# Turning attention probabilities with VectorE and SBUF moves in a gated cross-attention and expert layer

## The chip, the cores and the metric

One Trainium2 chip, one core. The metric is the device time of one execution in microseconds, median of several runs.

## The reference

16 blocks of 128 tokens, width 256. A cross attention with 16 heads of 64 reads a context of 128 rows of width 192 and one null key and value per head; then a router sends every token to one of 8 experts (256 to 1024 to 256, gelu). Cut to what matters:

```python
q = layer_norm(layernorm(x), g_norm) @ Wq;  k, v = split(ctx @ Wkv)   # 16 heads of 64
sim  = (q * s) @ (k * s).T                                            # with a null key ahead of k
attn = softmax(where(mask, sim, -max))
x = x + tanh(g_xattn) * layer_norm((attn @ v) @ Wout, g_out)
h = layernorm(x);  e = argmax(softmax(h @ Wr))
x = x + tanh(g_ffn) * pmax * (gelu(h @ W1[e] + b1[e]) @ W2[e] + b2[e])
```

## The kernel before

It is written engine by engine: each engine has its own program, and semaphores order them. Nothing reorders an engine's instructions, so the order in the text is the order on the chip.

**Attention.** 32 units: 4 groups (g) of 4 blocks, and in each group 8 pairs of heads (hp); n = 8 g + hp. In a unit, TensorE makes the scores of 4 blocks and 2 heads (`score`), VectorE takes the row maxima (`maxima`), ScalarE the exponentials in two halves with q's copy between them, VectorE the denominators, GpSimd multiplies by their reciprocals (`normalise`). The probabilities, eight squares of 128x128, must be turned before they weigh v: `turn_probs(n-1)` on TensorE into the PSUM banks ps_b and ps_c, `take_probs` on VectorE into SBUF, `weigh(n-1)` on TensorE into ps_c. `oT_high` (ScalarE) and `oT_low` (VectorE) split the result into two fp32r parts, and `add_out` adds the product with Wout into ps_acc. TensorE's order in unit n is

```python
score(n); add_out(n - 2); turn_probs(n - 1)
project_q(n + 1); project_k(n + 1); weigh(n - 1)
# the unit's v projections; side(n)
```

VectorE's is `maxima(n)`, a router part (`after_maxima`), `take_probs(n-1)`, the first denominator, `after_first_denominator`, `take_k(n+1)`, `after_keys`, the second denominator, `oT_low(n-1)`, its share of v's copies, `side(n)`. Side tasks use bank ps_a between two q projections: they turn the next group's context and x, make the null scores, turn h2, make the router's logits and counts. The router of group g - 1 runs in parts 0 to 7 between the steps of group g. `add_null` closes a group's output; `take_attention` copies it out of PSUM.

**Expert stage.** Tokens are listed by expert in DRAM. In unit 30 `early_tables` works out which expert and which rows the first five tiles have. SyncE then loads their weights (1 MB twice and a bias) and rows; `tile(i, j)` is `hidden`, `turn_next`, `outputs` on TensorE. The first tiles run beside the last group's router, whose tables (`late_tables`) release the rest. The weights use the SBUF region of the attention's splits, so SyncE waits for the last projections. SyncE's queue carries all these loads and, in the attention stage, the context of groups 2 and 3.

Of the kernel before, what the change touches and what calls it, by code (L numbers as in the profile page):

```python
# [21 lines left out]
P = 128  # L22
# [15 lines left out]
def flamingo_layer(nc, x, ctx_in, mask, g_xattn, g_ffn, g_norm, null_kv, w_q, w_kv, w_out,  # L38
                   g_out, w_r, w_1, b_1, w_2, b_2, out):
    B, N, D = x.shape  # L40
# [13 lines left out]
    SCALE = DH ** -0.5  # L54
    FC = F // P
# [12 lines left out]
    with ExitStack() as ctx:  # L68
# [100 lines left out]
        with ExitStack() as setup:  # L169
            wout_raw = on(setup, "wout_raw", [P, HP, D])  # L170
            wv_raw = on(setup, "wv_raw", [P, 2, INNER])
            nk_prod = on(setup, "nk_prod", [P, KD * H, DH])
            wq_raw = on(setup, "wq_raw", [P, KD, INNER])
            wk_raw = on(setup, "wk_raw", [P, 2, INNER])
        setup_size = HP * D + 2 * INNER + KD * H * DH + KD * INNER + 2 * INNER
        att_cur = sb("att_cur", [P, GT, D])
        stage = sb("stage", [P, GT, ROW])
        h2 = sb("h2", [P, GT, D])
# [3 lines left out]
        assert setup_size <= 2 * GT * D + GT * ROW + KD * GP + 4 * GT * P + 2 * GT * GP  # L182
        probsT = sb("probsT", [P, 2 * GT, P])
# [106 lines left out]
        probs_turned = sem("probs_turned")  # L290
        pT_ready = sem("pT_ready")
# [71 lines left out]
        def v_units(n):  # L363
            g, hp = divmod(n, HP)
            if n < 4:
                return ([(0, 0, b) for b in range(GT)], [(0, 1, 0), (0, 1, 1)], [(0, 1, 2)], [(0, 1, 3)])[n]
            if hp < 4:
                return [(g, 1, hp)]
            return [(g + 1, 0, hp - 4)] if g + 1 < NG else []

        V_UNITS = [u for n in range(UNITS) for u in v_units(n)]
        V_BY_DVE = ((0, 0, 1), (0, 0, 3), (0, 1, 1))
        V_BANKS = {(0, 0, 1): ps_c, (0, 0, 2): first_banks[2], (0, 0, 3): first_banks[3], (0, 1, 1): first_banks[2]}
# [15 lines left out]
        def _(sp):  # L389
# [26 lines left out]
            for g in range(2, NG):  # L416
                sp.wait_ge(side_ps, TASK_OF[g - 2, 1] + 1)
                load_context(g)
# [40 lines left out]
            for j in range(NB):  # L459
                weights(0, j, reused=False)  # L460
                if j == 0:
                    sp.wait_ge(listed, 16 * GT * (NG - 1))
                rows(0, j, reused=False)
# [182 lines left out]
        def _(pe):  # L646
# [89 lines left out]
            def add_out(n):  # L736
                g, hp = divmod(n, HP)
                pe.wait_ge(oT_low_ready, n + 1)
                if n == 0:
                    by_act, by_dve = v_counts((0, 1, 0))  # L740
                    pe.wait_ge(v_by_act, by_act)
                    pe.wait_ge(v_by_dve, len(V_BY_DVE))
# [10 lines left out]
            def turn_probs(n):  # L753
                units = v_units(n)
                if n == 0:
                    by_act, by_dve = v_counts((0, 0, 1))
                    pe.wait_ge(v_by_act, by_act)
                    pe.wait_ge(v_by_dve, by_dve)
                elif units:
                    pe.wait_ge(v_by_act, v_counts(units[0])[0])  # L760
                if n > 0:
                    pe.wait_ge(oT_low_ready, n)
                for half, bank in enumerate((ps_b, ps_c)):
                    pe.wait_ge(probs_ready, 2 * n + half + 1)
                    for j in range(GT):
                        ins = pe.transpose(bank[:, j * P:(j + 1) * P], probs[n % 2][:, half * GT + j, :], ident[:, :])  # L766
                    ins.then_inc(probs_turned, 1)

            def weigh(n):
# [6 lines left out]
                pe.wait_ge(pT_ready, 2 * n + 2)  # L776
                for b in range(GT):
                    for h in range(2):
                        ins = pe.matmul(ps_c[h * DH:(h + 1) * DH, b * P:(b + 1) * P],  # L779
                                        v_sb[:, half, b, at + h * DH:at + (h + 1) * DH], probsT[:, h * GT + b, :],  # L780
# [19 lines left out]
            def turn_h2(bank, k):  # L800
                for b in range(GT):
                    ins = pe.transpose(bank[:, b * P:(b + 1) * P], h2[:, b, k * P:(k + 1) * P], ident[:, :])
# [59 lines left out]
            keep_busy(ident[:, :], 16)  # L862
            pe.wait_ge(rows_in, 16 * N_ROWS)
            pe.transpose(ps_c[:, 0:P], as_rows[:, :], ident[:, :]).then_inc(cols_ps, 1)
            pe.wait_ge(c_in, 32)
            for c in range(2):
                turn_context(first_banks[c], c).then_inc(turned, 1)
            pe.wait_ge(xn_ready, 1)
            for k in range(KD):
                turn_x(first_banks[2 + k], k).then_inc(turned, 1)  # L870
            x_columns = xn_cur[:, 0:2, :].rearrange("p b d -> p (b d)")
            keep_busy(x_columns, 4)
            pe.wait_ge(wk_low, 2)
            project_k(0)
            keep_busy(x_columns, 2)
            pe.wait_ge(wq_low, 2)
            project_q(0)
            pe.wait_ge(wqn_ready, 1)
            null_scores(0, ps_c).then_inc(null_ps, 1)
            pe.wait_ge(mask_ready, 2)  # L880
            pe.wait_ge(pool_made, HEADS_MADE)

            for n in range(UNITS):
                score(n)
# [6 lines left out]
                if n + 1 < UNITS:  # L891
                    pe.wait_ge(q_ready, n + 1)
                    project_q(n + 1)
                    project_k(n + 1)
                if n >= 1:
                    weigh(n - 1)
                if n == 0:
                    pe.wait_ge(wv_low, 2)
                    pe.wait_ge(nsn_ready, 1)
                for unit in v_units(n):  # L900
                    project_v(unit)
                side(n)
                if n % HP == 0 and n > 0:
                    turn_null(n // HP - 1)
            add_out(UNITS - 2)
            turn_probs(UNITS - 1)
            weigh(UNITS - 1)
            turn_null(NG - 1)
            turn_rows(0, 0)
            add_out(UNITS - 1)  # L910
            add_null(NG - 1)


# [33 lines left out]
            tile(0, 0)  # L947
# [36 lines left out]
        def _(act):  # L984
# [98 lines left out]
            for n in range(UNITS):  # L1083
                exponentials(n, 0)
                if n + 1 < UNITS:
                    take_q(n + 1)
                exponentials(n, 1)
                if n >= 1:
                    oT_high(n - 1)
                for unit in v_units(n):  # L1090
                    take_v(unit)
                side(n)
                if n % HP == 0 and n > 0:
                    take_null(n // HP - 1)
            oT_high(UNITS - 1)
# [37 lines left out]
        def _(dve):  # L1133
# [118 lines left out]
            def router(last, part):  # L1252
# [23 lines left out]
                elif part == 4:  # L1276
                    dve.wait_ge(hpow_done, last + 1)
                    for b in range(GT):
                        ins = dve.tensor_scalar(h2[:, b, :], x2[:, b, :], mv_h[:, b, 0:1], rstd_h[:, b:b + 1],
# [38 lines left out]
            def tables(tiles, first_row, n0, n):  # L1318


                tile = iota_s[:, 0:n]
                by_tile = over(tile, 2, E)
                is_of, part = has[:, n0:n0 + n, :], t_a[:, 0:n, :]
# [8 lines left out]

# [326 lines left out]
```

## Time and profile before

| | |
|---|---|
| median of 3 runs | 533.85 us (533.66 to 536.4) |
| profiled execution | 536.6 us, its span 534.5 us |
| TensorE busy | 487.2 us, 91% |
| VectorE busy | 319.0 us, 60% |
| ScalarE, GpSimd busy | 223.6 us, 153.1 us |
| mean granted TensorE clock | 0.959 |
| DMA while the steady tiles run | 332 GB/s |

The units run from 36.9 to 366 us of the span, the expert tiles from 369 us to the end. The busy table gives each engine's share over the whole span, which averages stages with different limits. Idle time of an engine matters only where another waits for its next result; the chain of waits shows that.

### The profile page before, as it was taken

How to read it: one execution, taken by the hardware profiler on the slowest of the kernel's cores; microseconds unless marked ns; L12 is line 12 of the kernel's file. 1: busy time of each engine (PE TensorE's matmuls, PEld its weight loads, DVE VectorE, ACT ScalarE, POOL GpSimd, SP SyncE). 2: the span in 40 equal slices, each digit the busy share in tenths (PEclk: the TensorE clock that was granted, in tenths of full speed). 3: DMA queues.
4: the chain of work that ended last, by engine and by line, in shares of the span. 5: the costliest groups of instructions: out<-in, count | busy, mean ns of one | idle time of the engine just before them, and what ended most of it. 6: DMA issues, size and time to landing. Idle time of an engine off the chain costs nothing.

```text
span 534.5 us, 10433 instructions
## 1 busy us (share of the span) xinstructions
PE 487.2 (91%) x3571; PEld 419.6 (78%) x3571; DVE 319.0 (60%) x902; ACT 223.6 (42%) x840; POOL 153.1 (29%) x158
## 2 busy tenths in 40 slices
PE   5778899999999999999999989768997899999995
PEld 4467678888878887878887778556896799999994
DVE  3778976655797666798666886855654122222222
ACT  2305454545554644545644644522332133322331
POOL 3492641311532314532314331250213011111111
PEclk9759999999999999999999989979989799999998
DMA  7920100000100001000001000057926999999980
GB/s 207 288 82 1 41 2 1 2 0 1 40 2 2 1 2 40 2 1 2 1 2 40 2 1 2 1 208 280 376 92 226 364 365 337 312 355 327 334 284 17
DMA packets 44414, 62.04 MB, mean 116 GB/s; under 512 B 5254, under 2 KB 37449, under 8 KB 44364
## 3 DMA queue, kind: packets, MB, share of 16 engines
q1 hardware_dynamic: 41696, 56.95, 32.2%
q0 software_dynamic: 1728, 4.23, 2.2%
q8 instruction: 28, 0.46, 0.4%
q10 hardware_dynamic: 940, 0.21, 0.2%
q14 instruction: 22, 0.18, 0.1%
HBM read 55.96 MB, written 5.95 MB: 116 GB/s over the span
## 4 chain that ended last, share of the span: by engine, by line
PE 74%; DVE 14%; DMA 4%; issue 3%; SPq 2%; ACT 1%; POOL 0%; DVEq 0%; POOLq 0%
PE ps_acc L748 9%; PE ps_acc L927 7%; PE ps_s L927 6%; PE ps_a L690 6%; PE ps_b L700 6%; PE ps_c L937 6%; PE ps_c L779 5%; PE ps_b L937 5%; PE ps_d L678 5%; PE ps_s L731 5%; DMA wq_raw<-in_L_xattn_Wq_dram 3%; PE ps_b L766 2%; PE ps_c L766 2%; DVE rowmax L1504 2%; PE ps_s L724 2%
## 5 line engine op out<-in xcount | busy, mean ns | idle before, releaser
L1029 ACT ACTIVATE probs<-ps_s,nmax 128x128 f32<-128x128 f32 x256 | 90.5, 366 | 87.4 <-DVE nmax L1508 87.4
L592 POOL TENSOR_TENSOR probs<-probs,recip 128x512 f32<-128x512 f32 x64 | 67.7, 1058 | 203.4 <-DVE recip L1522 203.4
L748 PE MATMUL ps_acc<-wout_split,oT 128*128 128x256 f32 x384 | 56.3, 298 | 7.0 <-DVE oT L1540 4.4
L748 PEld LDWEIGHTS ps_acc<-wout_split,oT 128*128 128x128 f32 x384 | 49.7, 197 | 11.3 <-DVE oT L1540 8.1
L690 PE MATMUL ps_a<-x_split,wq_split 128*128 128x512 f32 x192 | 53.9, 417 | 4.0 <-DVE wq_split L1207 4.0
L620 POOL DMA_INDIRECT out_dram<-y_sb,xs_sb x20 | 19.8, 992 | 131.5 <-DVE y_sb L1572 124.9
L1504 DVE TENSOR_REDUCE rowmax<-ps_s 128x4 f32<-128x512 f32 x64 | 44.0, 687 | 21.7 <-PE ps_s L731 19.8
L1029 ACT ACTIVATION_READ_ACCUMULATOR probs<-ps_s,nmax 128x1 f32 x256 | 52.3, 204 | 0.0
L1106 ACT ACTIVATE hT<-ps_acc,b_cur 128x128 f32<-128x128 f32 x80 | 22.9, 369 | 55.3 <-PE ps_acc L927 46.2
L690 PEld LDWEIGHTS ps_a<-x_split,wq_split 128*128 128x128 f32 x192 | 34.7, 195 | 10.9 <-DVE wq_split L1207 4.9
L678 PE MATMUL ps_d<-ctx_split,wk_split 128*128 128x512 f32 x160 | 42.2, 394 | 0.0
L779 PEld LDWEIGHTS ps_c<-probsT,v_sb 128*64 128x64 f32 x512 | 27.4, 136 | 17.9 <-issue 9.3
L700 PE MATMUL ps_b<-wv_split,ctx_split 128*128 128x512 f32 x140 | 40.0, 415 | 1.5 <-DVE wv_split L1230 1.5
L927 PEld LDWEIGHTS ps_acc<-xsT,w_sb 128*128 128x128 f32 x320 | 39.6, 203 | 1.8 <-issue 1.4
L927 PEld LDWEIGHTS ps_s<-xsT,w_sb 128*128 128x128 f32 x320 | 38.7, 199 | 2.9 <-issue 2.6
L927 PE MATMUL ps_s<-xsT,w_sb 128*128 128x128 f32 x320 | 39.2, 283 | 1.9 <-issue 1.9
L779 PE MATMUL ps_c<-probsT,v_sb 128*64 128x128 f32 x512 | 35.0, 279 | 6.3 <-DVE probsT L1535 6.0
L927 PE MATMUL ps_acc<-xsT,w_sb 128*128 128x128 f32 x320 | 40.0, 286 | 0.7 <-DVE xsT L1484 0.6
L1106 ACT ACTIVATE hT<-ps_s,b_cur 128x128 f32<-128x128 f32 x80 | 22.7, 371 | 41.8 <-PE ps_s L927 37.1
L731 PEld LDWEIGHTS ps_s<-kT,qT 64*128 64x128 f32 x512 | 35.7, 197 | 0.9
L1024 ACT ACTIVATE qT<-ps_a 128x512 f32<-128x512 f32 x32 | 19.2, 599 | 41.2 <-PE ps_a L690 41.2
L1174 DVE COPY kT<-ps_d 128x512 f32<-128x512 f32 x32 | 22.0, 688 | 23.8 <-PE ps_d L678 23.5
(223 smaller groups left out, 854.7 us busy)
## 6 DMA issues: line engine op xcount, KB each, us to landing
w_sb<-in_L_ffn_W_dram SPq DMA_DIRECT2D x40, 1024.0 KB, 8.8
xs_sb<-rows_list SPq DMA_DIRECT2D x21, 130.0 KB, 5.3
b_sb<-in_L_ffn_b_dram SPq DMA_DIRECT2D x20, 128.0 KB, 9.7
x_sb<-in_x_dram SPq DMA_DIRECT2D x4, 512.0 KB, 8.5
ctx_sb<-in_ctx_dram SPq DMA_DIRECT2D x4, 384.0 KB, 4.9
rows_list<-filling SPq DMA_DIRECT2D x9, 130.0 KB
wq_raw<-in_L_xattn_Wq_dram SPq DMA_DIRECT2D x1, 1024.0 KB, 14.2
wout_raw<-in_L_xattn_Wout_dram SPq DMA_DIRECT2D x1, 1024.0 KB, 11.4
```

Of the source, the lines that this page charges most:

```text
L592: pool.tensor_tensor(part, part, over(recip[:, half, :], 2, P), ALU.mult).then_inc(probs_ready, 1)
L678: ins = pe.matmul(ps_d[:, :], wk_split[:, w, hp * P:(hp + 1) * P], ctx_split[:, g % 2, c, :], start=(i == 0), stop=(i == 4))
L690: ins = pe.matmul(ps_a[:, :], wq_split[:, w, k, hp * P:(hp + 1) * P], x_split[:, g % 2, t, k, :], start=(i == 0 and k == 0), stop=(i == 2 ...
L700: ins = pe.matmul(v_bank(unit), ctx_split[:, g % 2, c, b * P:(b + 1) * P], wv_split[:, w, half * GP:(half + 1) * GP], start=(i == 0), stop ...
L731: ins = pe.matmul(ps_s[:, h * GP + b * P:h * GP + (b + 1) * P], qT[p, cols], kT[p, cols], start=False, stop=True, skip_group_check=True)
L748: ins = pe.matmul(ps_acc[:, b * D:(b + 1) * D], oT[:, o, b * P:(b + 1) * P], wout_split[:, w, hp, :], start=(hp == 0 and b % 2 == 0 and i ...
L779: ins = pe.matmul(ps_c[h * DH:(h + 1) * DH, b * P:(b + 1) * P], v_sb[:, half, b, at + h * DH:at + (h + 1) * DH], probsT[:, h * GT + b, :], ...
L927: ins = pe.matmul(ps_h[par][:, f * P:(f + 1) * P], w1_sb[j][:, c, f * P:(f + 1) * P], xsT[par][:, c, :], start=(c == 0), stop=(c == KD - 1))
L937: ins = pe.matmul(ps_y[par], hT[par][:, f, :], w2_sb[j][:, f, :], start=(f == 0), stop=(f == FC - 1))
L1029: ins = act.activation(probs[n % 2][:, half * GT + b, :], ps_s[:, half * GP + b * P:half * GP + (b + 1) * P], ACT.Exp, bias=nmax[:, half, ...
L1106: act.activation(hT[par][:, f, :], ps_h[par][:, f * P:(f + 1) * P], ACT.Gelu, bias=b1_cur[par][:, f:f + 1]).then_inc(h_sb[par], 1)
L1504: dve.tensor_reduce(rowmax[:, half, :], ps_s[:, half * 512:(half + 1) * 512].rearrange("p (j n) -> p j n", n=P), AX_X, ALU.max).then_inc(r ...
```

## The change

- **Turning.** `turn_squares` on VectorE turns each 32x32 square in place of its own partitions (two instructions of 128x512). Then SyncE moves the squares across partitions: 16 moves a unit, each 32 partitions by 1 KB, from `probs_sq` to one of two `probsT` buffers. `turn_squares(n)` waits for the moves of n-1.
- **Lag.** `weigh`, `oT_high`, `oT_low` and `add_out` in unit n are all for unit n - 2.
- **Order.** TensorE: `score`, q, k, `weigh(n-2)`, `side`, v, `add_out(n-2)`. VectorE: `oT_low(n-2)` follows `take_k(n+1)`. ScalarE: `side` ahead of the v copies.
- **v projections** of group 0 are spread over five units and use ps_b, ps_c and one bank of ps_acc; each one waits for the copy of the one before it.
- **Early tables** in two parts: `early_experts` behind k's copy in unit 30, `early_rows` behind unit 30. SyncE loads the first tile's w1 and rows, then does the moves of unit 31, then loads w2 and the other tiles.
- **Run-out.** `hidden(0, 0)` runs ahead of `weigh(31)`.
- h2 shares att_cur's buffer.

```diff
+            def move_squares(n):
+                sp.wait_ge(squares_turned, 2 * n + 2)
+                if n > 1:
+                    sp.wait_ge(weighed, n - 1)
+                for i in range(NQ):
+                    for j in range(NQ):
+                        sp.dma_start(probsT[n % 2][i * SQ:(i + 1) * SQ, j, :, :],
+                                     probs_sq[j * SQ:(j + 1) * SQ, i, :, :]).then_inc(probsT_in, 16)
+
+            for n in range(UNITS - 1):
+                move_squares(n)
+                g, hp = divmod(n, HP)
+                if hp == 3 and g + 2 < NG:
+                    sp.wait_ge(side_ps, TASK_OF[g, 1] + 1)
+                    load_context(g + 2)
...
-            for j in range(NB):
+            e = expert_of(0, 0)
+            first_weights(e, 0, 0, reused=False)
+            sp.wait_ge(early_ready, 2)
+            sp.wait_ge(listed, 16 * GT * (NG - 1))
+            rows(0, 0, reused=False)
+            move_squares(UNITS - 1)
+            second_weights(e, 0, 0, reused=False)
+            for j in range(1, NB):
...
+                at = V_UNITS.index(unit)
+                if at > 1:
+                    pe.wait_ge(v_by_act, v_counts(V_UNITS[at - 1])[0])
+                    pe.wait_ge(v_by_dve, min(v_counts(V_UNITS[at - 1])[1], len(V_BY_DVE)))
...
             for n in range(UNITS):
                 score(n)
-                if n >= 2:
-                    add_out(n - 2)
-                if n >= 2 and (n - 1) % HP == 0:
-                    add_null(n // HP - 1)
-                if n >= 1:
-                    turn_probs(n - 1)
                 if n + 1 < UNITS:
-                    pe.wait_ge(q_ready, n + 1)
                     project_q(n + 1)
                     project_k(n + 1)
-                if n >= 1:
-                    weigh(n - 1)
+                if n >= 2:
+                    weigh(n - 2)
+                side(n)
                 if n == 0:
                     pe.wait_ge(wv_low, 2)
                     pe.wait_ge(nsn_ready, 1)
                 for unit in v_units(n):
                     project_v(unit)
-                side(n)
+                if n >= 2:
+                    add_out(n - 2)
+                if n >= 2 and (n - 1) % HP == 0:
+                    add_null(n // HP - 1)
                 if n % HP == 0 and n > 0:
                     turn_null(n // HP - 1)
+            weigh(UNITS - 2)
             add_out(UNITS - 2)
-            turn_probs(UNITS - 1)
+            turn_rows(0, 0)
+            pe.wait_ge(exp_done, 2 * UNITS)
+            hidden(0, 0)
             weigh(UNITS - 1)
             turn_null(NG - 1)
-            turn_rows(0, 0)
             add_out(UNITS - 1)
             add_null(NG - 1)
...
-            def take_probs(n):
-                for half, bank in enumerate((ps_b, ps_c)):
-                    dve.wait_ge(probs_turned, 2 * n + half + 1)
-                    dve.tensor_copy(probsT[:, half * GT:(half + 1) * GT, :],
-                                    bank[:, :].rearrange("p (j n) -> p j n", j=GT)).then_inc(pT_ready, 1)
+            def turn_squares(n):
+                if n > 0:
+                    dve.wait_ge(probsT_in, 16 * NQ * NQ * n)
+                for half in range(2):
+                    rows = slice(half * GT, (half + 1) * GT)
+                    dve.wait_ge(probs_ready, 2 * n + half + 1)
+                    dve.transpose(probs_sq[:, :, rows, :].rearrange("p i t b -> p t i b"),
+                                  probs[n % 2][:, rows, :].rearrange("p t (i a) -> p t i a", i=NQ)
+                                  ).then_inc(squares_turned, 1)
...
                 if n >= 1:
-                    take_probs(n - 1)
+                    turn_squares(n - 1)
                 denominator(n, 0)
                 after_first_denominator(n)
                 if n + 1 < UNITS:
                     take_k(n + 1)
+                if n >= 2:
+                    oT_low(n - 2)
                 after_keys(n)
                 denominator(n, 1)
                 null_probs(n)
-                if n >= 1:
-                    oT_low(n - 1)
...
+                if n == UNITS - 2:
+                    early_rows()
+            oT_low(UNITS - 2)
+            turn_squares(UNITS - 1)
+            norm_rows(0, 0)
+            take_rows(0, 0)
             oT_low(UNITS - 1)
```

## Rows read from the trace of the kernel before

**Rows 1.** Busy time of the engines in two stretches (window, length, busy us, clock, DMA, GB/s).
```profile
240.00:280.00 40.00, 39.87 (x333) 34.15 (x332) 27.74 (x88) 21.52 (x87) 9.31 (x9) 1.00 0.01 2
...
440.00:500.00 60.00, 60.00 (x414) 56.54 (x413) 15.51 (x42) 18.30 (x64) 7.87 (x8) 1.00 0.98 332
```

**Rows 2.** Chain that ended last, around unit 18 (start us, us, engine, tile, line).
```profile
210.52 1.92 PE ps_acc L796 x8
...
218.82 0.32 PE ps_s L724 x2
...
220.03 1.64 PE ps_acc L748 x12
...
222.54 1.38 PE ps_a L690 x6
...
225.05 1.02 PE ps_c L779 x16
...
226.07 1.36 PE ps_b L700 x5
```

**Rows 3.** Timeline of TensorE: start of a unit's scores, units 8, 16, 24, 26 to 31.
```profile
118.99 0.39 PE L724 MATMUL ps_s<-mask_bias,head_one 64*128 64x512 bf16 x2
...
197.36 0.39 PE L724 MATMUL ps_s<-mask_bias,head_one 64*128 64x512 bf16 x2
...
276.80 0.39 PE L724 MATMUL ps_s<-mask_bias,head_one 64*128 64x512 bf16 x2
...
297.34 0.39 PE L724 MATMUL ps_s<-mask_bias,head_one 64*128 64x512 bf16 x2
...
307.24 0.39 PE L724 MATMUL ps_s<-mask_bias,head_one 64*128 64x512 bf16 x2 [0.96 <-issue]
...
319.59 0.39 PE L724 MATMUL ps_s<-mask_bias,head_one 64*128 64x512 bf16 x2
...
328.74 0.39 PE L724 MATMUL ps_s<-mask_bias,head_one 64*128 64x512 bf16 x2
...
336.18 0.39 PE L724 MATMUL ps_s<-mask_bias,head_one 64*128 64x512 bf16 x2
...
349.78 0.61 PE L724 MATMUL ps_s<-mask_bias,head_one 64*128 64x512 bf16 x2 [4.98 <-issue]
```

**Rows 4.** VectorE's groups by form (busy us, mean ns of one).
```profile
L1535 DVE COPY probsT<-ps_b 128x512 f32<-128x512 f32 x32 | 22.0, 688 | 11.1 <-PE ps_b L766 10.6
...
L1145 DVE BATCH_NORM_STATS2 stats<-stage 128x6 f32<-128x256 f32 x16 | 5.6, 411 | 0.0
```

**Rows 5.** Timeline of VectorE: low_wout, maxima, router part 7, early tables, router part 1.
```profile
53.85 3.17 DVE L1237 TENSOR_TENSOR wout_split<-wout_raw,wout_split 128x1024 fp32r<-128x1024 f32 x2
...
331.78 0.17 DVE L1511 TENSOR_TENSOR null_diff<-nmax,nsn 128x8 f32<-128x8 f32 x1
...
339.52 0.18 DVE L1298 TENSOR_REDUCE r_sum<-r_b 128x4 f32<-128x32 f32 x1
...
342.05 0.17 DVE L1315 TENSOR_TENSOR taken<-taken,upto 128x8 f32<-128x8 f32 x1
...
343.85 0.14 DVE L1346 CAST tiles_i<-taken 128x8 int32<-128x8 f32 x1
...
348.60 0.17 DVE L1342 CAST row_i<-tile_f 128x5 int32<-128x5 f32 x1
...
372.71 1.67 DVE L1261 SCALAR_TENSOR_TENSOR att_cur<-att_cur,mv_a,gout_row 128x256 f32<-128x256 f32 x4
```

**Rows 6.** DMA issues: list filler on SyncE, one-row moves on ScalarE's queue, landing of xs_sb.
```profile
L471 SPq DMA_DIRECT2D rows_list<-filling x8: 332/332/364, 404.1 to 407.7; - x8
...
L991 ACTq DMA_DIRECT2D as_rows<-in_L_xattn_null_kv_dram x2: 230/252/273, 2.6 to 2.8; - x2
...
DMA to landing us min/median/max: 1.9/5.4/9.2
```

**Rows 7.** Chain that ended last: the first expert tile's hidden layer, after `add_null(3)`.
```profile
369.04 3.77 PE ps_s L927 x32
```

More of the change, by code:

```diff
@@ L54, in flamingo_layer @@
     SCALE = DH ** -0.5
+    SQ = 32
+    NQ = P // SQ
     FC = F // P
@@ L364, in v_units @@
             g, hp = divmod(n, HP)
[L365 to L369, printed above, removed]
+            if n < 2:
+                return ([(0, 0, 0), (0, 0, 1)], [(0, 0, 2), (0, 0, 3), (0, 1, 0)])[n]
+            if n < 5:
+                return [(0, 1, n - 1)]
+            if hp == 0:
+                return [(g, 0, GT - 1)]
+            if hp < 5:
+                return [(g, 1, hp - 1)]
+            return [(g + 1, 0, hp - 5)] if g + 1 < NG else []
         V_UNITS = [u for n in range(UNITS) for u in v_units(n)]
-        V_BY_DVE = ((0, 0, 1), (0, 0, 3), (0, 1, 1))
-        V_BANKS = {(0, 0, 1): ps_c, (0, 0, 2): first_banks[2], (0, 0, 3): first_banks[3], (0, 1, 1): first_banks[2]}
+        V_BY_DVE = ((0, 0, 1), (0, 0, 3))
+        V_BANKS = {(0, 0, 1): ps_c, (0, 0, 3): ps_c, (0, 1, 0): first_banks[2]}
         def v_bank(u):
@@ L751, in add_out @@
                 ins.then_inc(out_added, 1)
[L753 to L762, printed above, removed]
-                for half, bank in enumerate((ps_b, ps_c)):
[L764 to L767, printed above, removed]
             def weigh(n):
@@ L801, in turn_h2 @@
                 for b in range(GT):
-                    ins = pe.transpose(bank[:, b * P:(b + 1) * P], h2[:, b, k * P:(k + 1) * P], ident[:, :])
+                    ins = pe.transpose(bank[:, b * P:(b + 1) * P], att_cur[:, b, k * P:(k + 1) * P], ident[:, :])
                 return ins
@@ L944, in tile @@
                 outputs(i, j)
-            tile(0, 0)
+            keep_busy(ident[:, :], 16)
+            pe.wait_ge(rows_in, 16 * N_ROWS)
+            pe.transpose(ps_c[:, 0:P], as_rows[:, :], ident[:, :]).then_inc(cols_ps, 1)
+            pe.wait_ge(c_in, 32)
+            for c in range(2):
+                turn_context(first_banks[c], c).then_inc(turned, 1)
+            pe.wait_ge(xn_ready, 1)
+            for k in range(KD):
+                turn_x(first_banks[2 + k], k).then_inc(turned, 1)
+            x_columns = xn_cur[:, 0:2, :].rearrange("p b d -> p (b d)")
+            keep_busy(x_columns, 4)
+            pe.wait_ge(wk_low, 2)
+            project_k(0)
+            keep_busy(x_columns, 2)
+            pe.wait_ge(wq_low, 2)
+            project_q(0)
+            pe.wait_ge(wqn_ready, 1)
+            null_scores(0, ps_c).then_inc(null_ps, 1)
+            pe.wait_ge(mask_ready, 2)
+            pe.wait_ge(pool_made, HEADS_MADE)
+            for n in range(UNITS):
+                score(n)
+                if n + 1 < UNITS:
+                    project_q(n + 1)
+                    project_k(n + 1)
+                if n >= 2:
+                    weigh(n - 2)
+                side(n)
+                if n == 0:
+                    pe.wait_ge(wv_low, 2)
+                    pe.wait_ge(nsn_ready, 1)
+                for unit in v_units(n):
+                    project_v(unit)
+                if n >= 2:
+                    add_out(n - 2)
+                if n >= 2 and (n - 1) % HP == 0:
+                    add_null(n // HP - 1)
+                if n % HP == 0 and n > 0:
+                    turn_null(n // HP - 1)
+            weigh(UNITS - 2)
+            add_out(UNITS - 2)
+            turn_rows(0, 0)
+            pe.wait_ge(exp_done, 2 * UNITS)
+            hidden(0, 0)
+            weigh(UNITS - 1)
+            turn_null(NG - 1)
+            add_out(UNITS - 1)
+            add_null(NG - 1)
+            turn_next(0, 0)
+            outputs(0, 0)
             pe.wait_ge(acc_free, NG)
@@ L1316, in router, with table_parts, expert_table @@
                     dve.sem_inc(placed, 1)
-            def tables(tiles, first_row, n0, n):
-                tile = iota_s[:, 0:n]
+            def table_parts(n0, n):
+                return iota_s[:, 0:n], has[:, n0:n0 + n, :], t_a[:, 0:n, :]
+            def expert_table(tiles, n0, n):
+                tile, is_of, part = table_parts(n0, n)
                 by_tile = over(tile, 2, E)
-                is_of, part = has[:, n0:n0 + n, :], t_a[:, 0:n, :]
                 link(dve.tensor_tensor_scan(ends[:, :], ones_e[:, :], tiles, 0.0, ALU.mult, ALU.add))
@@ L1331, in tables, with row_table @@
                 link(dve.tensor_copy(eid_i[:, n0:n0 + n], tile_f[:, 0:n]))
+            def row_table(first_row, n0, n):
+                tile, is_of, part = table_parts(n0, n)
                 link(dve.scalar_tensor_tensor(out=starts[:, :], in0=starts[:, :], scalar=float(-P), in1=first_row,
@@ L1348, in early_tables, with early_rows @@
                 link(dve.tensor_copy(tiles_n[:, :], tiles_i[:, :]))
-                tables(tiles_n[:, :], region[:, :], 0, EARLY)
+                expert_table(tiles_n[:, :], 0, EARLY)
+                dve.sem_inc(early_ready, 1)
+            def early_rows():
+                row_table(region[:, :], 0, EARLY)
                 dve.sem_inc(early_ready, 1)
```

87 lines of the change are left out of this document (22 added, 65 removed).

## The prediction

> **What bounds it.** I read the busy table first, then the busy time by stage, then the chain of waits. In the attention stage TensorE is busy 39.9 of 40 us and VectorE 27.7 [rows 1], so a unit lasts as long as its TensorE instructions. The chain shows them in order: scores 1.2 us (218.82 to 220.03), 1.64 us of output projection (`add_out`), the eight transposes of the probabilities, 1.38 us of q, 1.13 of k, 1.02 of weighing, 1.36 of v [rows 2]. The transposes are the gap between `add_out`'s end and q's start, 222.54 - 221.67 = 0.87 us. The starts of the score give each unit's length [rows 3]: 78.4 us for the eight units of group 1, 79.4 for group 2, 59.4 for the first six of group 3. Then unit 30 takes 13.6 us, 5.0 of it a stall for k, since VectorE runs the early tables before it copies k. The attention sum is complete 32.9 us after unit 30 started, at 369.04 [rows 3, 7]. So what counts is what the end of each TensorE unit waits for, and the run-out behind unit 30.
>
> **Removed.** 0.87 us of TensorE in each of 32 units, 28 us in all if nothing takes its place, and the 5.0 us stall. VectorE loses two PSUM copies of 0.69 us a unit [rows 4].
>
> **Added on VectorE.** Two square transposes of 128x512. No such instruction ran. The nearest rows are one-pass 512-element operations of 0.69 us [rows 4]; two passes would be 1.4, and nothing in the rows suggests less than 0.5. I take 0.69: 1.4 us a unit, VectorE even. One page speaks to the same thing: the Trainium skill, "Vector Engine (DVE) Microarchitecture Reference", says that the 32x32 transpose sustains one element per cycle per lane. With its 0.96 GHz from "VectorE: DVE Perf Modes" that is an estimate of 0.53 us before fixed cost; the sum would be under 1 us shorter. No run here shows it yet.
>
> **Added on SyncE.** Sixteen moves a unit of 32 rows of 1 KB. A 128-row move holds the queue 0.33 us, a one-row move 0.23 to 0.27 [rows 6]; with about 0.04 between two I take 0.35, so the last starts 5.3 us after the first. Bounds: 0.27 and, if small moves cost as much as the 0.5 pitch of the list filler (8 in 4 us), 0.5. Landing: the smallest for 130 KB is 1.9 us [rows 6]; for 32 KB I take 1.6, bounds 1.4 and 2.4. From the start of the square transposes to the data: 1.4 + 0.1 + 5.3 + 1.6 = 8.4 us, bounds 7.0 and 11.4. `turn_squares(n)` waits for the moves of n-1, so a unit can't be shorter than this; at 8.4 it is under most units below and costs little. Behind that wait on VectorE stand the denominators, the k copy (so the next scores) and `oT_low`.
>
> The Trainium skill, "DMA: Bandwidth & Descriptors", gives about 2.0 us fixed per transfer; by that the path would be 8.8 us and the end about 1 us later in the run-out.
>
> **Moved: the place where I expect the loss.** Before, `add_out(n-2)` came right after the scores and its `oT_low` was a unit old. Now `add_out(n-2)` closes the unit, and its `oT_low(n-2)` stands on VectorE behind maxima(n), a router part, the squares, a denominator and the k copy. Maxima end 3.2 us after the score's start (331.95 - 328.74) [rows 3, 5]. So a unit lasts at least 3.1 + router + 1.4 + 0.4 + 0.7 (k) + 0.7 (`oT_low`) + 1.65 (`add_out`) = 7.95 + router. TensorE alone gives 1.3 + 1.4 + 1.15 + 1.05 + side + 1.36 + 1.65 = 7.9 + side. Before, the router delayed the next score only through k, 2.35 us earlier. Router part 7 takes 342.22 - 339.52 = 2.7 us, parts 1 and 2 take 1.7, part 0 and 3 about 2.0 (four statistics of 0.41 and the short ones behind them) [rows 4, 5]; part 4 the same.
>
> Also `side(n)` now stands ahead of v and `add_out`. For the h2 turn it waits for the k copy (and in the last group for h2 itself), which v and the old order covered. And projection q(n+1) comes 1.3 us after the score, not 4, so it meets VectorE's part of the last side task.
>
> Group 2, unit by unit: 10.8 (part 7 before `oT_low`), 10.45 (with the 1.92 of `add_null` [rows 2]), 9.6 (VectorE was held at `acc_done` and frees ps_a late), 9.8 (part 1), 9.55 (null scores), 11.2 (h2 turn waits for k at 7.65, then 0.45 + 1.36 + 1.65), 9.6, 8.1: 79.1 against 79.4. Group 1 has no part 7 in its first unit: 77.4 against 78.4. Of the 7 us that the transposes give back per group, 1 at most is left.
>
> Group 0: unit 0 does two v projections fewer (-2.6). In unit 1 three of them share two banks: the third waits until VectorE has copied the second, and that copy stands behind low_wout (3.2 us) [rows 5] and the statistics. Start of unit 3 about +0.6; five plain units then give 0.87 each back, less 0.3: -3.0 at unit 8.
>
> Group 3, units 24 to 29: 10.8, 10.0, then 12.2 (parts 0 and 1 before `oT_low`; 9.9 before [rows 3]), 13.75 (parts 3, then 4 inside; side waits 9.7 us for h2, then v and `add_out`; 12.35 before), 9.6, 9.15: 65.5 against 59.4, +6.1.
>
> Run-out, from unit 30's start: VectorE does maxima 3.1, part 7 to 6.0, squares(29), k, `oT_low`, the expert table (14 of the 22 instructions between 343.85 and 348.77, 3.2 us of 4.9), the denominators, the row table 1.7 [rows 5], maxima(31) from 14.75 to 16.5, squares(30) to 17.9. Moves land at 24.9. Weigh, ACT's copy and `oT_low(30)` end at 27.5; only then squares(31), to 28.9; moves land at 35.9; weigh, two copies, `add_out`, `add_null`: 42.1. Before it was 32.9. `hidden(0, 0)` fits into the wait, but the router chain behind `add_null` is VectorE's, so its 3.8 us [rows 7] aren't won. +9.2. Weights for tile 1 are now queued behind the moves: w2, w1, w2 and two biases are 3.3 MB, 10 us at 332 GB/s [rows 1], from 34.7 to 46.3 with landing, where the rows of tile 1 are wanted at 45.4: +1.
>
> **Sum.** -3.0 - 1.0 - 0.3 + 6.1 + 9.2 + 1.0 = +12.0 us. The profiled execution took 536.6 us (span 534.5), 2.75 over the median 533.85. 536.6 + 12.0 = 548.6 there, so a median of 545.9; I say 546.
>
> The Trainium skill, "VectorE: DVE Perf Modes", "Rules for kernel authors", advises TensorE for a full 128x128 transpose where a PSUM result will do. Here each of those costs 0.11 us of TensorE plus its share of a copy, and that rule points the way of my sum.
>
> **Rivals.** (1) *Faster: `oT_low` isn't late.* If the oT of two units back is there by the end of v, TensorE sets all units and keeps 0.87 x 31 = 27 us, and the run-out costs 10: 517 (514 to 531 with part of it kept). TensorE's 99.7% share [rows 1] speaks for it, the router parts against it. It turns on one time: `oT_low` must be ready 6.3 us + side after the score starts. 17%. (2) *No change.* The units give back what the run-out takes: about 10 us over 30 units, 0.35 us each: 531.2 to 536.5. 9%. (3) *The moves are the bound.* At 0.42 us a move and 1.9 of landing the path is 9.7 us, at its upper bounds 11.4. Then units of 8 to 10 us go to that: at 9.7 about 4 us a group more and 3 in the run-out, 562; at 11.4 30 x 1.5 = 45, 590. The one-row moves speak against, the 0.5 pitch for it. 18%. (4) *My forecast*, 537 to 555: 56%.
>
> **Numbers.** 0.5%, 2.7 us, is about what a measurement tells from no change. Faster 0.17 (rival 1), same 0.09 (rival 2), slower 0.74 (forecast and rival 3). Range: 8 in 10 leaves out the lower half of rival 1 and the upper half of rival 3: 527 to 566. The likeliest case's own is 537 to 555.
>
> **What would show it.** Square transposes of 0.6 to 0.75 us. Moves at 0.30 to 0.40 pitch, 8 to 9 us from squares to landing. In units 8, 16, 24 and 26, idle TensorE ahead of `add_out`, released by oT; in units 13, 21 and 27 idle ahead of the h2 turn. Unit 30 near 10.8 and no 5 us stall. `add_null(3)` ending 42 us after unit 30's start, with two waits of TensorE on moves in it. The steady expert stage unchanged. I am wrong if units with a router part are as short as those without, if squares take twice as long, or if the run-out is under 36 us.

## The result: 649.8 us against 534.1, slower

The changed kernel took 649.83 us (median of 4 runs, 649.16 to 653.09), the kernel before 534.12 us (4 runs, 533.66 to 536.4) beside it: 1.219 times the time, 95% interval 1.214 to 1.225. The direction was as forecast. The size was not: 546 was forecast with a range to 566, so the loss is 116 us and not 12.

The account by stage, from the starts of the units' scores and the copy of the attention sum (`att_cur`), each in its profiled execution. e6 is an experiment below: the changed kernel with the moves made cheap. The one other difference is that VectorE's next squares wait there only for a store, not for the last landing. The column "forecast" holds the terms of the prediction's sum; all three columns behind "before" are differences from it.

| stretch | before, us | forecast | after | e6 |
|---|---|---|---|---|
| start to unit 8 | 119.0 | -3.0 | +15.3 | -2.5 |
| units 8 to 15 | 78.4 | -1.0 | +27.4 | +0.2 |
| units 16 to 23 | 79.4 | -0.3 | +23.6 | +0.4 |
| units 24 to 29 | 59.4 | +6.1 | +21.3 | +10.6 |
| unit 30 to the sum | 32.9 | +9.2 | +25.8 | +9.9 |
| the rest | 165.4 | +1.0 | +0.4 | +2.0 |
| all (span) | 534.5 | +12.0 | +113.7 | +20.6 |

The loss is spread over all groups of units and is not larger where the router parts are. That alone speaks for something every unit pays. The starts of units 8, 16, 24, 30 and 31 in the timeline of TensorE of the changed kernel (start us, us), against [rows 3]:

```profile
134.25 0.39 PE L751 MATMUL ps_s<-mask_bias,head_one 64*128 64x512 bf16 x2
...
239.97 0.39 PE L751 MATMUL ps_s<-mask_bias,head_one 64*128 64x512 bf16 x2
...
342.99 0.39 PE L751 MATMUL ps_s<-mask_bias,head_one 64*128 64x512 bf16 x2
...
423.69 0.61 PE L751 MATMUL ps_s<-mask_bias,head_one 64*128 64x512 bf16 x2
...
436.38 0.61 PE L751 MATMUL ps_s<-mask_bias,head_one 64*128 64x512 bf16 x2
```

Units 8 to 29 take (423.69 - 134.25) / 22 = 13.16 us each, before 9.87 ([rows 3]: (336.18 - 118.99) / 22). The page of the changed kernel says in two rows what sets them, the shares of the chain that ended last and the square transposes (busy us, mean ns, idle time before them):

```profile
SPq 38%; PE 31%; DVE 13%; DMA 10%; issue 6%; ACT 1%; DVEq 0%; POOL 0%; POOLq 0%
SPq L428 36%; DMA probsT<-probs_sq 7%; PE ps_acc L887 5%; PE ps_c L897 5%; PE ps_s L887 5%; PE ps_b L897 5%; DVE probs_sq L1556 4%; PE ps_acc L773 2%; DVE rowmax L1522 2%; DMA wk_raw<-in_L_xattn_Wkv_dram 2%; PE ps_c L790 2%; PE ps_s L758 1%
...
L1556 DVE STREAM_TRANSPOSE probs_sq<-probs 128x512 f32<-128x512 f32 x64 | 41.7, 690 | 65.3 <-DMA probsT<-probs_sq 65.2
```

SPq L428 is SyncE issuing moves ("SPq" is its queue, and an issue holds the queue until the next one can start): 36% of the chain, more than all of TensorE. VectorE idles 65 us ahead of the squares because the moves of the unit before are not in. The view of one tile, `probsT`, has the issue itself (ns min/median/max, first and last start) and who waits:

```profile
L428 SPq DMA_DIRECT2D probsT<-probs_sq x512: 507/591/1900, 49.6 to 470.3; - x171
...
  ACT oT L1053: 115.8, 32
  PE ps_c L790: 79.9, 25
  DVE probs_sq L1556: 65.2, 24
```

A piece of the chain, from the last landing of unit 29's moves through unit 30's (start us, us):

```profile
441.48 1.85 DMA probsT<-probs_sq
...
443.98 0.68 DVE probs_sq L1556
444.68 0.51 SPq L428
...
446.08 0.59 SPq L428
446.71 0.59 SPq L428
...
454.33 1.83 DMA probsT<-probs_sq
...
456.29 1.99 PE ps_c L790 x16
458.30 0.61 ACT oT L1053
...
459.54 1.31 DVE probs_sq L1556 x2
460.87 0.54 SPq L428
...
470.31 1.88 DMA probsT<-probs_sq
...
482.38 1.24 DVE att_cur L1399
```

446.71 - 446.08 = 0.63 us from one move to the next. With 1.38 us of squares, 0.1, fifteen such steps of 0.63 and 1.85 of landing, the path is 12.8 us, where 8.4 was forecast and 11.4 was the upper bound. The last two trips, for units 30 and 31, stand one behind the other (443.98 to 456.16, 459.54 to 472.19), in order as forecast.

The clock comes second. Busy time of the engines from 240 to 280 us in the changed kernel, against [rows 1]:

```profile
240.00:280.00 40.00, 30.96 (x207) 25.43 (x207) 21.15 (x59) 15.80 (x64) 14.09 (x13) 0.87 0.21 56
```

TensorE was busy 31 of 40 us, its granted clock 0.87 in this stretch and not 1.00: a mean over time at the two levels, 1.2 and 2.4 GHz, in a stretch in which it waited for the moves again and again. Over the run its busy time is 512.8 us for the same 3315 matmuls that take 475.2 in e6. So at most 38 us of the 93 between the two lie in slower instructions, less where a wait would have taken their place.

### The profile page after: what moved, and what is told of

Its sections match the earlier page's. It is cut to its first block, busy times and chain, and to the rows that moved or that the text cites. A ratio compares the mean times of both kernels' runs of the same rounds, so it can differ in the third digit from the quotient of the medians.

```text
span 648.2 us, 10495 instructions
## 1 busy us (share of the span) xinstructions
PE 512.8 (79%) x3315; PEld 434.4 (67%) x3315; DVE 313.7 (48%) x901; ACT 220.3 (34%) x841; POOL 152.2 (23%) x158
## 4 chain that ended last, share of the span: by engine, by line
SPq 38%; PE 31%; DVE 13%; DMA 10%; issue 6%; ACT 1%; DVEq 0%; POOL 0%; POOLq 0%
SPq L428 36%; DMA probsT<-probs_sq 7%; PE ps_acc L887 5%; PE ps_c L897 5%; PE ps_s L887 5%; PE ps_b L897 5%; DVE probs_sq L1556 4%; PE ps_acc L773 2%; DVE rowmax L1522 2%; DMA wk_raw<-in_L_xattn_Wkv_dram 2%; PE ps_c L790 2%; PE ps_s L758 1%; PE ps_a L820 1%; PE ps_b L727 1%; DVE wq_split L1220 1%
## 5 line engine op out<-in xcount | busy, mean ns | idle before, releaser
L790 PE MATMUL ps_c<-probsT,v_sb 128*64 128x128 f32 x512 | 45.1, 330 | 80.0 <-DMA probsT<-probs_sq 79.9
L790 PEld LDWEIGHTS ps_c<-probsT,v_sb 128*64 128x64 f32 x512 | 35.9, 165 | 91.9 <-issue 91.9
L1522 DVE TENSOR_REDUCE rowmax<-ps_s 128x4 f32<-128x512 f32 x64 | 44.0, 687 | 71.2 <-PE ps_s L758 70.3
L773 PEld LDWEIGHTS ps_acc<-wout_split,oT 128*128 128x128 f32 x384 | 61.7, 236 | 20.9 <-DVE oT L1562 18.5
L773 PE MATMUL ps_acc<-wout_split,oT 128*128 128x256 f32 x384 | 64.5, 329 | 12.8 <-DVE oT L1562 12.8
L1556 DVE STREAM_TRANSPOSE probs_sq<-probs 128x512 f32<-128x512 f32 x64 | 41.7, 690 | 65.3 <-DMA probsT<-probs_sq 65.2
L713 PE MATMUL ps_a<-x_split,wq_split 128*128 128x512 f32 x192 | 55.2, 424 | 6.3 <-DVEq L1464 4.1
L1053 ACT ACTIVATE oT<-ps_c 128x512 fp32r<-128x512 f32 x32 | 19.1, 598 | 115.8 <-PE ps_c L790 115.8
L727 PE MATMUL ps_b<-wv_split,ctx_split 128*128 128x512 f32 x145 | 53.0, 507 | 0.1
L758 PEld LDWEIGHTS ps_s<-kT,qT 64*128 64x128 f32 x512 | 38.9, 210 | 1.2
L758 PE MATMUL ps_s<-kT,qT 64*128 64x128 f32 x512 | 39.0, 294 | 0.0
```

The source lines that it names most:

```text
L713: ins = pe.matmul(ps_a[:, :], wq_split[:, w, k, hp * P:(hp + 1) * P], x_split[:, g % 2, t, k, :], start=(i == 0 and k == 0), stop=(i == 2 ...
L758: ins = pe.matmul(ps_s[:, h * GP + b * P:h * GP + (b + 1) * P], qT[p, cols], kT[p, cols], start=False, stop=True, skip_group_check=True)
L773: ins = pe.matmul(ps_acc[:, b * D:(b + 1) * D], oT[:, o, b * P:(b + 1) * P], wout_split[:, w, hp, :], start=(hp == 0 and b % 2 == 0 and i ...
L1522: dve.tensor_reduce(rowmax[:, half, :], ps_s[:, half * 512:(half + 1) * 512].rearrange("p (j n) -> p j n", n=P), AX_X, ALU.max).then_inc(r ...
L1556: dve.transpose(probs_sq[:, :, rows, :].rearrange("p i t b -> p t i b"), probs[n % 2][:, rows, :].rearrange("p t (i a) -> p t i a", i=NQ)) ...
```

## Experiments

**e1: moves by themselves.** A kernel of transfers alone, sixteen in each group and then a wait; nothing of the layer is computed.

```
sp.dma_start(d_kernel[i * 32:(i + 1) * 32, j, :, :], sq[j * 32:(j + 1) * 32, i, :, :])  # L44
sp.dma_start(d_rows128[:, b, :], src[:, b, :])                                          # L49
sp.dma_start(d_rows1[0:1, b, :], src[0:1, b, :])                                        # L65
sp.dma_start(d_rows32[32:64, b, :], x[b, 0:32, :])                       # L69, x is in DRAM
```

> A kernel with nothing but transfers on SyncE's queue, 16 of a kind at a time, each kind on a line of its own; it computes nothing of the reference. Theory (a move between two SBUF places is dear to issue, 0.59 us in the changed kernel against 0.33 for 128 rows from SBUF to DRAM): the kernel's own 32-row moves take 0.59 us here too, with nothing beside them. If the rows count, 128 rows take far longer and 1 row 0.25; if it is the kind SBUF to SBUF, 32 rows from DRAM take 0.35 and those from SBUF 0.59 whatever their rows. Rival (crowding by the other engines of the kernel): here they take 0.33. The lone moves, each waited for, should land 1.8 to 1.9 us after their issue.

Issue of a transfer by line (ns min/median/max, then first and last start in us):

```profile
L44 SPq DMA_DIRECT2D d_kernel<-sq x16: 557/590/592, 17.9 to 27.3; - x16
L49 SPq DMA_DIRECT2D d_rows<-src x16: 511/601/602, 29.2 to 38.7; - x16
L65 SPq DMA_DIRECT2D d_rows<-src x16: 527/589/591, 75.1 to 84.6; - x16
L69 SPq DMA_DIRECT2D d_rows<-in_x_dram x16: 365/421/422, 86.3 to 93.2; - x16
```

Between two places of SBUF an issue holds the queue 0.59 us whether it moves one row or 128; from DRAM 0.42. With 256 B rows it is 0.59 too. One move alone, with a wait behind each, is issued in 0.51 and lands 1.7 us later, so all but 0.08 us of the hold is there without a crowd. On ScalarE's queue an issue takes 0.61; both queues together did 8 each in 5.0 to 5.3 us, and ScalarE's alone did its 8 in 5.0. The cost is in the count and the kind of issues, per queue. (One larger transfer, 512 KB between two places of SBUF right behind a store of 2 MB, held SyncE for 2.09 us. Whether its size did that or what stood before it, no run tells.)

**e2 and e3: fewer moves.** The changed kernel with 1 and with 8 of the 16 moves from unit 2 on:

```
+                        if i * NQ + j >= moves_of(n):   # 16 for n < 2, then 1 (e2) or 8 (e3)
+                            continue
```

> The changed kernel with 16 moves in units 0 and 1 and one in every later unit; the other squares of later units are left as they were, so the attention is not the reference's and the number of expert tiles may differ. Theory (the 16 issues alone made the loss, 15 x 0.63 = 9.5 us of the 12.8 us path from the square transposes to the data): the path shrinks to 1.4 + 0.1 + 1.9 = 3.4 us, no unit waits for moves, and the attention stage is what the new order makes it, 9.6 to 9.9 us a unit by the forecast: score of unit 31 at 340 to 350 us, end at 530 to 545. Rival (the new order costs much by itself): units stay over 11 us. Second rival (the order costs nothing): units at 9.0 us, score of unit 31 at 325.

> The same with eight moves in every unit from 2 on. Theory: path 1.4 + 0.1 + 7 x 0.63 + 1.85 = 7.8 us, under a unit of 9.7, so the time is within 8 us of the one with one move: it only costs where the run-out waits twice, 4.4 us each. Rival (every move adds its 0.63 us to every unit, since SyncE's queue is on the chain whatever the slack): 31 x 7 x 0.63 = 137 us more than with one move.

e2 took 557.21 us (1.0438, interval 1.0397 to 1.0479), e3 558.89 (1.0469, 1.0424 to 1.0515). The squares that aren't moved stay stale and change the routing, and e2 has one expert tile more, 7.25 us. Without it the two are 8.9 us apart, and 6.5 of these lie in the run-out (from unit 30's start to the sum 36.7 us in e2, 43.2 in e3), which was put at 8.8. Units 8 to 29 took 10.32 and 10.43 us each. So 8 moves, a path of 1.4 + 0.1 + 7 x 0.63 + 1.85 = 7.8 us, cost almost nothing in the body, and 16 cost 2.8 us a unit: the path counts from where it is as long as the unit, some 10.3 us. And with the moves nearly gone the new order still costs 10 us over these units, nearly all of it in units 24 to 29 (69.5 us in e2, 70.3 in e3, 59.4 before).

**e4: the early tables in two parts, alone, on the kernel before.**

```
-                    if hp == 6:
-                        early_tables()          # ahead of the k copy
+                    if hp == 6:
+                        early_tables()          # experts: behind the k copy
...
+                if n == UNITS - 2:
+                    early_rows()                # behind side(n)
```

> The kernel before with one part of the change alone: the early tables in two parts, the expert table behind the copy of k in unit 30, the row table behind unit 30. Theory: the 5.0 us stall of TensorE in unit 30 goes, and the run-out behind it gives some of it back because the row table stands ahead of maxima(31): 529 to 531, 3 to 5 us faster. Rival (the run-out waits for VectorE anyway, which does the same work): 534.

533.41 us, 0.9977 (0.9951 to 1.0003): no change that can be told. Unit 30 lasted 8.6 us instead of 13.6, but VectorE has the same tables to make before the next maxima, which start at 350.90; here is that piece of e4's chain:

```profile
348.04 0.59 DVE oT L1550
...
349.70 0.46 DVE tile_g L1344
350.90 0.70 DVE rowmax L1514
...
369.18 1.24 DVE att_cur L1390
```

The sum is copied at 369.18, before at 369.07: the 5.0 us of idle TensorE were VectorE's work seen from the other side. The prediction lists that stall among what is removed; its sum didn't use it, as the run-out was added up along VectorE.

**e5: two queues.** The changed kernel whole; SyncE issues 10 moves, ScalarE 6.

```
                     for j in range(NQ):
+                        if i * NQ + j >= BY_SP:
+                            continue
...
+                for m in range(BY_SP, NQ * NQ):
+                    i, j = divmod(m, NQ)
+                    act.dma_start(probsT[n % 2][i * SQ:(i + 1) * SQ, j, :, :],
+                                  probs_sq[j * SQ:(j + 1) * SQ, i, :, :]).then_inc(probsT_in, 16)
...
                 exponentials(n, 1)
+                if n >= 1:
+                    act_moves(n - 1)
```

> The changed kernel, whole, but of the 16 moves of a unit SP issues 10 and ACT the last 6, after its exponentials. Theory (the moves are slow because one queue issues them one after another, 0.63 us each): path of the squares to the last data falls from 12.8 us to 1.4 + 0.1 + 10 x 0.63 + 1.85 = 9.6 us, a unit from 12.7 us to 10.5 to 11.5 (ACT has 3.9 us more to do), the run to 565 to 600 us. Rival (the transfers crowd each other or the memory, whoever issues them): a unit stays at 12.5 us or more and the run within 1% of 650 us.

568.68 us, 1.0641 (1.0591 to 1.0691): 81 us of the 116 are gone though every byte moves as before. A unit is 10.6 us. Both numbers lie where they were expected.

**e6: one store, four loads.**

```
+                sp.dma_start(squares[n % 2], probs_sq[:, :, :, :].rearrange("p i t b -> p i (t b)")
+                             ).then_inc(squares_out, 16)
+                sp.wait_ge(squares_out, 16 * (n + 1))
...
                 for i in range(NQ):
+                    sp.dma_start(probsT[n % 2][i * SQ:(i + 1) * SQ, :, :, :].rearrange("a j t b -> a j (t b)"),
+                                 squares[n % 2, :, i, :].rearrange("(j a) n -> a j n", j=NQ)
+                                 ).then_inc(probsT_in, 16)
```

> The changed kernel, whole, but the 16 moves are one store of the squares to DRAM and 4 loads from there (32 partitions each), 5 issues a unit instead of 16. Theory (the count of issues sets the path): 1.4 + 0.1 + 0.35 + 1.9 + 4 x 0.42 + 1.9 = 7.3 us, which is what 8 moves have (7.8 us); a unit is 10.0 to 10.4 us, and the run 545 to 560 us, about what was forecast for the whole change. Rival (moving 512 KB a unit or waiting for any transfer is what costs): over 600 us.

556.12 us, 1.0403 (1.0358 to 1.0448). It moves twice the bytes, through DRAM, and is 94 us faster than the change. One trip in its chain:

```profile
361.34 1.31 DVE probs_sq L1563 x2
...
362.67 2.67 DMA squares<-probs_sq
...
365.36 0.30 SPq L434
...
365.71 0.43 SPq L434
...
366.19 0.42 SPq L434
...
366.65 3.04 DMA probsT<-squares
```

8.35 us, 1 more than I had put, since both landings are near 3 us; still what the prediction had assumed for the 16 moves (8.4). So for TensorE e6 is the kernel that the prediction described, and it came out 22 us over before, where 12 were forecast. For VectorE it is a lighter one: `turn_squares(n)` waits for the store of n-1 and not for the loads, so the path doesn't bound the unit from below. e3 has that bound, with a path of 7.8 us, and its 558.9 is within 3 us of e6, 2.9 us of which lie ahead of unit 8, where units 0 and 1 still have 16 moves. So the bound costs little at that length.

**e7: one move, lag of one unit.** e2 with the order of before on TensorE, `oT_low(n-1)` at the unit's end, and ScalarE's order to match:

```
                 score(n)
+                if n >= 2:
+                    add_out(n - 2)
...
                     project_k(n + 1)
-                if n >= 2:
-                    weigh(n - 2)
...
+                if n >= 1:
+                    weigh(n - 1)
```

> One move a unit after unit 1 (the other 15 left out: the probabilities that weigh the values are then mostly stale, and the tile count may differ, one more tile being 7.25 us), and the order of the kernel before given back: output projection right behind the scores, weighing one unit behind. Theory (with the moves taken out, what is left of the loss, 557.2 against 534 with one tile more, is the new order): 530 to 536 us, 537 to 543 with one more tile; units 24 to 29 back at 59 to 62 us. Rival (the squares on VectorE cost it, 1.38 us a unit where it now holds up more): stays at 550 or more.

586.39 us, 1.0971 (1.0934 to 1.1007): a clear miss, 29 us slower than e2. One row of its waits (us in total, times, longest):

```profile
PE ps_c L800 <- DMA probsT<-probs_sq: 65.3, 28, 11.2
```

Not all of it is the one move's. Units 0 and 1 still have 16 moves, and with a lag of one unit TensorE waits for them at once: 17.6 of the 29 us lie ahead of unit 8, 11.2 of them in a single wait. The one move shows in units 8 to 29: 38.2 us of this wait in 19 pieces, 2.0 us each, and 240.3 us for these units against 227.1 in e2. Squares come behind the maxima, and even one move adds 0.5 of issue and 1.8 of landing, which TensorE's q and k projections don't cover. So the second unit of lag is not what costs; to take it back costs 13 us more, with one move a unit.

**e8: sixteen moves that nobody waits for,** in units 0 to 27 of the kernel before.

```
+                sp.wait_ge(probs_turned, 2 * n + 2)
+                for i in range(4):
+                    for j in range(4):
+                        sp.dma_start((b2_sb, xs_sb)[n % 2][j][i * 32:(i + 1) * 32, 0:256],
+                                     filling[j * 32:(j + 1) * 32, 0:256]).then_inc(unread_in[n % 2], 16)
```

> The kernel before, whole, with 16 moves between partitions on SP in each of units 0 to 27 (32 partitions x 1 KB each, as in the change), released by the turned probabilities, and nobody waits for them. Theory (only the wait for the moves costs): 533 to 538 us, although SP is as busy as in the changed kernel. Rival (their traffic slows TensorE, VectorE or the other transfers, or the clock): 545 us or more, with longer instructions.

537.75 us, 1.007 (1.0039 to 1.0101). In the profiled execution no unit is longer by more than 0.05 us: its busy time from 118 to 300 us is

```profile
118.00:300.00 182.00, 178.13 (x1437) 149.15 (x1434) 132.34 (x382) 96.56 (x386) 59.19 (x56) 1.00 0.22 59
```

against 178.16 of TensorE and a clock of 1.00 before, with the DMA engines at 0.22 instead of 0.03. Where the 0.7% of the timed runs comes from stays open. The traffic as such costs at most some 5 us of the 116.

**e9 and e10: the order mended in e6.** e9 moves weighing between q and k on TensorE, and `oT_low(n-2)` ahead of the router part and the k copy on VectorE. e10 also turns unit 31's squares ahead of `oT_low(30)`.

```
                     project_q(n + 1)
-                    project_k(n + 1)
-                if n >= 2:
-                    weigh(n - 2)
+                if n >= 2:
+                    weigh(n - 2)
+                if n + 1 < UNITS:
+                    project_k(n + 1)
...
                 denominator(n, 0)
+                if n >= 2:
+                    oT_low(n - 2)
                 after_first_denominator(n)
```

> e6 (one store, four loads), whole, with the order mended in two places: TensorE weighs n-2 between the q and the k projection instead of behind both, and VectorE runs oT_low(n-2) behind the first denominator, ahead of the router part and the k copy. Theory (what e6 still loses, 556 against 534, is in the units that add_out ends, because oT_low stands behind the k copy and, in units 25 and 26, behind 2.44 and 1.3 us of router parts): units 24 to 29 fall from 70.0 to 61 to 65 us, groups 1 and 2 from 78.5 and 79.9 to 72 to 78, the run to 530 to 545. Rival (the chain scores, maxima, squares sets the unit and not oT_low, or TensorE waits for the moves once weigh is earlier): 552 to 560.

> e9 with one more exchange, in the run-out: VectorE turns the squares of unit 31 ahead of oT_low(30), not behind it. Theory (the run-out is two trips of the moves one after the other, 12.7 and 11 us in e6): the second store starts some 8 to 9 us earlier and the run is 5 to 9 us under e9. Rival (the end of the run-out hangs on the transfers of the first expert tile behind it on SP, not on the squares): within 2 us of e9.

559.45 us (1.0494, 1.0417 to 1.0571) and 559.3 (1.0494, 1.042 to 1.0569): no gain, and e6 had 1.0403. Half of the theory held: units 24 to 29 fell from 70.0 to 65.6 us in e9, and TensorE's wait for `oT_low` ahead of `add_out` over the run from 23.6 to 7.8. But units 8 to 23, expected at 144 to 156 us, rose from 158.4 to 161.9. Weighing now stands before its data, and part of the wait moved there: between 118 and 277 us the wait for `oT_low` fell from 6.7 to none, and that for the moves rose from none to 4.9. What else lengthened these units stays open. Over the whole run, e6 and e9:

```profile
PE ps_acc L780 <- DVE oT L1569: 23.6, 13, 4.8
...
PE ps_c L797 <- DMA probsT<-squares: 8.1, 6, 3.3
```

```profile
PE ps_c L797 <- DMA probsT<-squares: 21.5, 14, 3.4
...
PE ps_acc L780 <- DVE oT L1570: 7.8, 7, 2.3
```

In e10 the run-out came no earlier: the sum was copied 34.3 us after unit 31 started (392.13 - 357.80) against 33.2 in e9 (388.20 - 355.01). In e9 TensorE waited only 0.55 us for these data, behind `hidden(0, 0)`, so no more than that was to be won; in e10 it didn't wait, but its `hidden(0, 0)` took 5.5 us and not 3.8. No version tried that waits for moved squares beats the kernel before.

## Why the prediction was wrong

**The step that failed is "Added on SyncE".** It took 0.35 us a move from the hold of a transfer from SBUF to DRAM and of a one-row load from DRAM [rows 6], and 0.5 as the upper bound. Measured: 0.63 (0.59 hold, 0.04 between). These two were picked as near in size, which between two places of SBUF doesn't matter (e1: 1 to 128 rows all 0.59 to 0.60), and they differ in kind, which does (from DRAM 0.42, SBUF to SBUF 0.59). The kernel before makes no SBUF to SBUF transfer, so its trace couldn't give the bound of 0.5. Fifteen steps of 0.28 us more are 4.2, and the landing adds 0.25: the path was 12.8 us and not 8.4. The landing was right within the bounds: 1.85 against 1.6, 1.4 to 2.4. The Trainium skill, "DMA: Bandwidth & Descriptors", "Anatomy of one DMA", has about 2.0 us fixed per transfer, for transfers that GpSimd issues. The 1.85 here is on SyncE's queue and behind the issue; it lies near that figure, which wasn't the one in doubt.

**Rival 3 is what happened, beyond its bounds.** Its working, carried on from 11.4 to 12.8, gives 30 x (12.8 - 9.9) = 87 us in the units and 2 x (12.8 - 8.4) = 9 in the run-out, on top of the forecast's 12: 108 us, against 113.7. It had 18%. That the cost is one queue issuing one move after another is shown from four sides: e1 (the same 0.59 without a kernel around it), e3 (half the moves, almost all of it gone), e5 (same moves, two queues) and e6 (5 issues, twice the bytes); e8 shows that the traffic is not it. The Trainium skill, "Perfetto Trace Analysis", "DMA Optimizations", says that spreading transfers over the engines that can issue them may help when the issuing engine is full of slices. e5 agrees, 649.8 to 568.7 us.

**"A unit can't be shorter than this"** was right, and it decides: 13.16 us a unit for a path of 12.8. That it "costs little" hung on the 8.4.

**Removed: 0.87 us of TensorE a unit.** Gone from the trace, and taken back within the groups: groups 1 and 2 are 78.5 and 79.9 us in e6 against 78.4 and 79.4. Nearly that was forecast (77.4 and 79.1). **The 5.0 us stall** is worth nothing (e4).

**Added on VectorE: 0.69 us each.** Measured 0.690. The estimate from the Trainium skill, "Vector Engine (DVE) Microarchitecture Reference", "The reshape front-end and per-opcode configuration" (one element per cycle and lane, 0.53 us before fixed cost), lies 0.16 under it; no run tells how much of that is fixed.

**Moved.** With a path as assumed (e6) the place of the loss is as forecast: TensorE waits 23.6 us in all for `oT_low` ahead of `add_out`, in units 24 and 26 among others (1.40 and 4.85 us), where the kernel before waits 4.4. That these waits are what e6 loses is argued and not shown: e9 took 15.8 us of them away, and the run got no shorter. What the new order costs beyond the moves, some 22 us, is measured; its cause is shown only in part. The terms: start to unit 8 -2.5 (forecast -3.0), groups 1 and 2 +0.2 and +0.4 (-1.0, -0.3), units 24 to 29 +10.6 (+6.1), run-out +9.9 (+9.2), the rest +2.0 (+1.0). The agreement up to unit 8 is in part luck. The sum written there comes to 0.6 - 5 x 0.87 + 0.3 = -3.45 and not -3.0, and of the 2.5 us measured 1.6 were won before unit 0 began, which no term has; the eight units themselves took 0.8 less. The largest miss is in units 26 and 27: 12.2 and 13.75 us were put, and in e6 they take 311.06 - 296.34 = 14.7 and 326.67 - 311.06 = 15.6. Two stretches of e6's chain show why:

```profile
297.18 1.24 DVE att_cur L1406
...
304.39 2.44 DVE att_cur L1281 x4
...
307.46 0.69 DVE oT L1569
...
308.20 2.93 PE ps_acc L780 x12
...
320.85 1.09 PE ps_a L821 x4
321.94 0.85 PE ps_d L821 x4
322.79 2.13 PE ps_b L734 x5
324.93 1.81 PE ps_acc L780 x12
```

and the busy time of the engines over these two stretches, and over the first `add_out` alone:

```profile
296.34:308.20 11.86, 7.01 (x55) 5.34 (x53) 10.57 (x29) 4.56 (x20) 3.21 (x3) 0.87 0.14 52
308.20:326.67 18.47, 14.15 (x82) 12.15 (x83) 10.56 (x37) 5.98 (x22) 4.12 (x4) 0.71 0.26 84
308.20:311.20 3.00, 3.00 (x14) 2.78 (x16) 2.04 (x7) 0.00 (x0) 0.98 (x1) 0.50 0.55 162
```

The copy of the attention sum (1.24 us) stands before maxima(26), which I had left out; the normalisation takes 2.44 us and not 1.67, the value from the run-out [rows 5]; and TensorE, busy 7.0 of 11.9 us ahead of it, then works at a granted clock of 0.71 in the mean and 0.50 while `add_out` runs (308.20 to 311.20). `add_out` takes 2.93 us there and not 1.65, the h2 turns 1.94 and not 0.9, v 2.13 and not 1.36. The kernel before had shown two of these prices in the same place, unit 26 and the start of 27:

```profile
303.98 2.44 DVE att_cur L1261 x4
...
309.98 2.93 PE ps_acc L748 x12
```

In unit 27 side waits until 9.8 us after the start (9.7 was forecast), and the excess is all in these slower instructions. So a wait of TensorE can cost more than its length, and the working had priced every instruction behind a wait at full clock. With a path near the assumed one the runs gave 556 (e6) and 559 (e3), where 546 was forecast: inside the stated range, with the loss in the forecast's direction.

**Rivals 1 and 2** needed groups that get shorter. In no version with the new order did groups 1 and 2 by more than 0.6 us each.

## What to carry to other kernels

Price a new transfer by a row of the same kind, source and destination memory both, not of the same size; where the trace has none, say that its upper end is open. Take the price of an instruction from the place in the trace where it will run: the one behind a stall was there to read. Multiply the time from one issue to the next by the count on one queue, add what stands before and behind, and set that against the unit: as long as it is shorter it costs little in the units, and beyond it every unit pays the whole difference. A stall of one engine is worth removing only if the engine that it waits for has less to do afterwards.

## What the runs showed of the hardware

- An issue between two places of SBUF holds SyncE 0.59 to 0.60 us (ScalarE 0.61) for 1 to 128 rows and for 256 B or 1 KB rows, 0.51 when it stands alone; from DRAM to SBUF 0.42 to 0.43; SBUF to DRAM 0.34 (e1, e6). The landing took 1.7 to 1.8 us in the median for 1 to 32 rows, 2.1 for 128 (e1).
- Two queues issued side by side nearly as fast as one alone: 8 moves each in 5.0 and 5.3 us against 5.0 (e1), 0.59 and 0.62 us an issue (e5).
- Through DRAM and back with 5 issues took 8.35 us, directly with 16 issues 12.8 us (e6, after).
- 448 moves of 32 KB that nobody waits for left TensorE's busy time as it was, 178.13 us against 178.16, and VectorE's at 132.3 against 131.5 (e8).
- Behind a stretch in which it was busy 7.0 of 11.9 us, TensorE had a granted clock of 0.50, the lower of its two levels (1.2 GHz): `add_out`'s twelve matmuls took 2.93 us there, 1.7 where it is 1.00 (e6; 1.64 in [rows 2]).
